# Transposed query and key operands in a two-layer attention kernel: made by the DMA engines, not by TensorE and ScalarE

## The chip, the cores and the metric

The kernel runs on one core of one Trainium2 chip. The metric is the device time of one execution in microseconds (us); the time before is the median of three runs. One further execution was recorded by the hardware profiler, and all rows below come from it.

## The reference, cut to what matters

Two transformer layers work on one sequence of 2048 tokens with 128 channels and 16 heads of 8 channels. Layer 0 adds causal attention and a routed mixture of 16 experts with four routing rounds. Layer 1 adds two attentions (one with a single key and value head shared by all 16 query heads, one with a key and value head for each) and a small gated mixture of four experts. What matters here is the attention:

```python
scores = jnp.einsum('bhtd,bhsd->bhts', q, k) / jnp.sqrt(jnp.float32(D))
scores = jnp.where(causal[None, None], -jnp.inf, scores)
att = jax.nn.softmax(scores, axis=-1)
y = jnp.einsum('bhts,bhsd->bhtd', att, v)
```

The first is computed for 16 heads three times over: once in layer 0, twice in layer 1.

## The kernel before

The heads are worked on in groups of four. Layer 0 has the groups 0 to 3, layer 1 the groups 4 to 11, so there are 12 in all. The 2048 tokens are 16 tiles of 128, or 4 chunks of 512 tokens.

**Operands.** Query and key values in float32 are split into three bfloat16 parts each and packed into 64 columns a head (`pack`, L464 and L467): `qtok` and `ktok` have tokens on the partitions and 4 heads x 64 columns a tile. There is one such pair; it is packed by GpSimd for most groups (`pool_qk`), by VectorE for groups 0 and 4. The matrix products need the 64 columns on the partitions. So for each chunk and each of K and Q, `turn` (L591, TensorE) transposes eight 128x128 bfloat16 blocks into the PSUM bank `misc`, and `read_turn` (L969, ScalarE) copies that bank into `kT` or `qT`. A group has eight such turns, the kernel 96. `qT` and `kT` exist twice, for groups of even and odd number; each holds two pairs of heads (index a) by 2048 tokens.

**Order of work.** A group needs 40 steps, and at every step two things are done for two different groups. For the later group (gb) four score units are computed in query-major order (`scores`, L646), one a head, up to 512 keys wide; VectorE takes the maximum of each row of each unit (L1169, or L1165 on the causal diagonal). Row maxima become two more rows of `qT`: TensorE transposes them (`turn_max`, L601), ScalarE copies them (L974), and SyncE moves them with four small DMAs (`max_to`, L391). For the group before it (ga) the scores are computed again in key-major order (`scores_t`, L621, with the mask by L625 and L628 on the diagonal), ScalarE takes the exponential (L989), and TensorE multiplies by the values in float32 (`weigh`, L660). `turn_out` (L609) transposes results. One pass over the 40 steps is called an iteration here; in it a third group (gt) may be packed.

**Where the turns stand.** `TURN_AT` puts the turns of chunks 1 to 3 of gb at steps 0, 1, 6, 7, 17 and 18, and `TURN_NEXT_AT` puts those of chunk 0 of gt at steps 32 and 33. Steps are cut into chunks of 4, 8, 12 and 16 steps; the last four steps of each chunk are on the diagonal. Score units go to the PSUM banks `sq0`, `sq1` and, where no transposes pass through it, `misc`.

**Outside the iterations.** Group 0's score steps are done without a ga, spread over waits for transfers in layer 0's expert rounds (`WINDOWS`): steps 0 to 7 in the gather of round 1, 8 to 15 in the scatter of round 2, 16 to 23 in its gather, 24 to 31 and 32 to 39 in round 3. Group 4's are done at the entry of layer 1, beside a projection (L744, L751). In the gathers GpSimd issues 16 indirect DMAs (L515) and VectorE scales what has landed (L1385), a quarter at a time, between two steps each.

**Queues.** SyncE (SP) issues the loads, the DMAs of the expert rounds and `max_to`, in program order. GpSimd packs group g only once `turned` says that all turns of the group before are done.

## Time and profile before

| | |
|---|---|
| median of 3 runs | 2064.86 us (2064.35 to 2065.09) |
| the profiled execution | 2068.54 us |
| its span in the trace | 2065.9 us |
| TensorE busy | 1745.8 us, 85% |
| VectorE busy | 1394.3 us, 67% |
| ScalarE busy | 1169.3 us, 57% |
| mean granted TensorE clock | 0.89 |

In the rows below PE is TensorE's matrix multiply, PEld its weight load, DVE VectorE, ACT ScalarE, POOL GpSimd, SP SyncE. L591 is line 591 of the kernel before. Busy time is the union of an engine's instructions. Ten of the twelve iterations between 556 and 1877 us have both a ga and a gb; in the others only ga is left.

### The profile page before, as it was taken

The page shows a single profiled execution, that of the slowest core. Times are in us where ns is not written, and L with a number is a line of the kernel's source. Part 1 is how long each engine was busy: PE and PEld are TensorE (multiplying, and loading weights), DVE is VectorE, ACT ScalarE, POOL GpSimd, SP SyncE. Part 2 cuts the span into 40 slices and gives each one's busy share as a digit, 9 for nine tenths or more (in the row PEclk, how much of TensorE's full clock was granted, in tenths as well). Part 3 has the DMA queues.
Part 4 walks back from the last instruction along what each step waited for, and adds up shares of the span by engine and source line. Part 5 has one row for each costly group of instructions (what it writes and reads, how often), then busy time and mean ns, then how long its engine had stood idle before and what let it go on. Part 6 is the DMA issues. An engine that isn't in the chain of part 4 may idle for free.

```text
span 2065.9 us, 36437 instructions
## 1 busy us (share of the span) xinstructions
PE 1745.8 (85%) x13524; PEld 815.7 (39%) x13524; DVE 1394.3 (67%) x3656; ACT 1169.3 (57%) x1589; POOL 292.3 (14%) x330
## 2 busy tenths in 40 slices
PE   4853968769799999985689898999999999999798
PEld 3853936639333323223222233333333332323355
DVE  4534364473688888803768898888898989891322
ACT  2321413314377777795213777777777777778643
POOL 3033031240320100000040313010101101000000
PEclk8875957859799999998556999999999999999899
DMA  7211202102100000000000000000000000000000
GB/s 269 61 44 42 61 26 61 55 31 61 30 2 2 2 1 2 2 1 1 1 1 1 2 1 2 2 2 2 2 1 2 1 2 2 2 1 36 1 1 21
DMA packets 42060, 43.21 MB, mean 21 GB/s; under 512 B 4656, under 2 KB 37808, under 8 KB 40480
## 3 DMA queue, kind: packets, MB, share of 16 engines
q1 hardware_dynamic: 37280, 30.47, 4.6%
q0 software_dynamic: 4608, 10.43, 1.6%
q8 instruction: 111, 1.82, 0.4%
q14 instruction: 61, 0.50, 0.1%
HBM read 25.09 MB, written 15.40 MB: 20 GB/s over the span
## 4 chain that ended last, share of the span: by engine, by line
PE 64%; DVE 20%; issue 5%; ACT 4%; POOL 4%; DMA 2%; DVEq 0%; ACTq 0%; POOLq 0%
PE oacc L660 18%; PE sq L646 15%; DVE mpart L1169 9%; PE st L897 6%; PE sq L907 5%; DVE consts L1165 4%; PE st L621 3%; PE st L803 3%; POOL xs_dram L507 3%; PE misc L591 3%; ACT xT L989 2%; PE misc L646 2%; DVE masked L1165 2%; PE sq L813 1%; PE st L751 1%
## 5 line engine op out<-in xcount | busy, mean ns | idle before, releaser
L1169 DVE TENSOR_REDUCE mpart<-sq 128x1 f32<-128x512 f32 x972 | 629.2, 684 | 121.8 <-PE sq L646 95.3
L646 PE MATMUL sq<-big 64*128 64x512 bf16 (+3 forms) x1548 | 545.5, 385 | 106.9 <-DVE mpart L1169 63.1
L989 ACT ACTIVATE big<-st 128x1024 f32<-128x1024 f32 x480 | 429.8, 895 | 215.8 <-PE st L621 122.7
L660 PE MATMUL oacc<-big 128*32 128x512 f32 (+3 forms) x1920 | 446.1, 543 | 1.4 <-ACT big L980 1.4
L660 PE MATMUL oacc<-xT,big 128*32 128x512 f32 (+3 forms) x1920 | 446.1, 543 | 0.0
L989 ACT ACTIVATE xT<-st 128x1024 f32<-128x1024 f32 x480 | 429.3, 894 | 0.4
L621 PE MATMUL st<-big 64*128 64x512 bf16 (+3 forms) x1920 | 384.2, 350 | 28.1 <-ACT xT L989 18.6
L646 PEld LDWEIGHTS sq<-big 64*128 64x128 bf16 x1548 | 135.8, 94 | 601.9 <-DVE mpart L1169 426.7
L1165 DVE CUSTOM_DVE_ANT_0 consts<-sq,mask_row 128x384 bf16<-128x384 f32 (+3 forms) x576 | 265.6, 488 | 47.1 <-PE sq L646 36.3
L969 ACT ACTIVATE big<-misc 128x1024 bf16<-128x1024 bf16 x96 | 98.3, 1024 | 159.0 <-PE misc L591 159.0
L1068 ACT ACTIVATE y<-st 128x512 f32<-128x512 f32 x124 | 74.1, 597 | 169.1 <-PE st L897 169.1
L621 PEld LDWEIGHTS st<-big 64*128 64x128 bf16 x1920 | 103.4, 94 | 115.5 <-ACT big L989 56.8
L646 PE MATMUL misc<-big 64*128 64x512 bf16 (+3 forms) x372 | 138.0, 371 | 12.7 <-DVE mpart L1165 4.5
L897 PE MATMUL st<-big,y 128*128 128x128 f32 x992 | 140.2, 287 | 1.8 <-DVE big L1371 1.6
L897 PEld LDWEIGHTS st<-big,y 128*128 128x128 f32 x992 | 129.1, 203 | 2.6 <-DVE big L1371 2.1
L907 PE MATMUL sq<-big,y 128*128 x992 | 129.7, 275 | 0.0
L464 POOL CAST big<-big 128x512 bf16<-128x512 f32 x120 | 71.0, 621 | 402.0 <-PE misc L591 398.4
L1169 DVE TENSOR_REDUCE mpart<-misc 128x1 f32<-128x512 f32 x180 | 123.0, 683 | 3.2 <-PE sq L646 2.7
L907 PEld LDWEIGHTS sq<-big,y 128*128 128x128 f32 x992 | 120.2, 192 | 0.0
L628 PE MATMUL st<-bcon 64*128 64x128 bf16 x768 | 112.2, 219 | 0.0
L1369 DVE COPY y<-big 128x512 f32 x124 | 54.4, 439 | 82.3 <-PE st L897 76.7
L660 PEld LDWEIGHTS oacc<-big 128*32 128x32 f32 x1920 | 69.9, 108 | 99.3 <-issue 77.1
(203 smaller groups left out, 1845.6 us busy)
## 6 DMA issues: line engine op xcount, KB each, us to landing
big<-in_w SPq DMA_DIRECT2D x8, 1024.0 KB, 13.6
y<-xs_dram SPq DMA_DIRECT2D x28, 256.0 KB, 3.0
ys_dram<-big SPq DMA_DIRECT2D x28, 256.0 KB, 2.4
big<-big SPq DMA_DIRECT2D x192, 2.0 KB
xs_dram<-big POOLq DMA_DIRECT2D x1, 1984.0 KB, 13.4
big<-in_moe_w SPq DMA_DIRECT2D x1, 1728.0 KB, 6.9
x<-in_x SPq DMA_DIRECT2D x1, 1024.0 KB, 5.5
xs_dram<-xn,slot POOLq DMA_INDIRECT x64, 2.2
```

The costliest lines, as they stand in the source:

```text
L464: steps(eng.tensor_copy(dst[:, :, :, D * col:D * col + D], left))
L621: m = pe.matmul(st[a_][:, b, off:512], kT[gpar][rows[b], a_, tok(j)], qT[gpar][rows[b], a_, 512 * c + off:512 * c + 512], start=True, stop ...
L628: m = pe.matmul(st[a_][:, b, off:off + 128], eye64[rows[b], 0:128], mask64[rows[b], 0:128], start=False, stop=True)
L646: pe.matmul(o[:, 0:n], qT[gpar][rows, h // 2, tok(t)], kT[gpar][rows, h // 2, 512 * kc:512 * kc + n], start=True, stop=True).then_inc(sq_d ...
L660: m = pe.matmul(oacc[32 * h:32 * h + 32, off:512], vpad[gpar][:, j, h, :], probs[s % 2][h // 2][:, h % 2, off:512], start=(j == 0), stop=( ...
L897: m = pe.matmul(banks[2 + i % 2][:, tok(k)], w1s[:, i % 2, tok(k)], xsT[:, i % 2, :], start=True, stop=True)
L907: m = pe.matmul(sq[i % 2][:, 0:C], hT[:, i % 3, tok(k)], w2[:, bass.ds(e * FF + k * C, C)], start=(k == 0), stop=(k == KF - 1))
L969: act.activation(to[gpar][:, :, 512 * c:512 * c + 512], view, ACT.Copy).then_inc(turn_read, 1)
L989: act.activation(probs[s % 2][a_][:, :, off:512], st[a_][:, :, off:512], ACT.Exp)\
L1068: act.activation(hT[:, s % 3, :], banks[2 + s % 2], ACT.Silu).then_inc(silu_done, 1)
L1165: dve.tensor_tensor_reduce(masked[UNIT_BANK[HG * s + h]][:, 0:n], unit[:, 0:n], mask_row[:, 512 - n:512], 1.0, -3.0e38, ALU.add, ALU.max, ...
L1169: dve.tensor_reduce(m, unit[:, 0:n], AX.X, ALU.max).then_inc(max_done, 1)
```

## The change

`turn` on TensorE and `read_turn` on ScalarE are gone. SyncE issues two transposing DMAs a chunk instead, one for K and one for Q, each of 128 partitions x 1024 bfloat16 elements (256 KB) in SBUF and into SBUF: 8 a group, 96 in all. `qT` and `kT` get the layout tile, pair of heads, column (before: pair, token). A semaphore for each chunk says that its two transfers landed.

All eight of group gt are issued in the iteration in which gt is packed: chunk 0 to 3 at steps 28, 32, 36 and 39 of that iteration, after waits on `qk_packed` and on `scores_t` of ga, whose operands lie in the same buffers. The group's first use is step 0 of the next iteration. For groups 0 and 4 all eight are issued at once, before their first step; for group 1 all at once after the last expert tile. `max_to` writes in the new layout. The steps at which `misc` is kept free of score units are fewer (`MISC_STEPS`).

```diff
-TURN_AT = {0: (1, "K"), 1: (1, "Q"), 6: (2, "K"), 7: (2, "Q"), 17: (3, "K"), 18: (3, "Q")}
-TURN_NEXT_AT = {32: (0, "K"), 33: (0, "Q")}
+TURN_AT = {28: 0, 32: 1, 36: 2, 39: 3}
...
-TURN_STEPS = {*TURN_AT, *TURN_NEXT_AT, *MAX_AT, *OUT_AT, MAX_LAST_AT, OUT_LAST_AT}
+MISC_STEPS = {*MAX_AT, *OUT_AT, MAX_LAST_AT, OUT_LAST_AT}
...
-            return part(T).bitcast(BF16).rearrange("p (a t) -> p a t", a=2)
+            return part(T).bitcast(BF16).rearrange("p (t a k) -> p t a k", a=2, k=P)
...
+        def turn(sp, g, par, c):
+
+            for dst, src in ((kT, ktok), (qT, qtok)):
+                sp.dma_start_transpose(dst[par][:, 4 * c:4 * c + 4, :, :].rearrange("p t a k -> p (t a) k"),
+                                       src[:, 4 * c:4 * c + 4, :, :].rearrange("p t h r -> p (t h r)"))\
+                  .then_inc(turned[c], 16)
+
         def sp_attention(sp, gp, ga, gb, gt, par, slot0, part_=None):
...
-            for s in range(*(part_ or (0, NSTEP))):
+            lo, hi = part_ or (0, NSTEP)
+            if ga is None and lo == 0:
+                need(sp, st_done, 2 * NSTEP * gb)
+                sp.wait_ge(pads_set, 1)
+                sp.wait_ge(qk_packed, gb + 1)
+                for c in range(NCH):
+                    turn(sp, gb, pb, c)
+            if part_ == (NSTEP, NSTEP):
+                sp.wait_ge(down_done, NS * LAYERS)
+                sp.wait_ge(qk_packed, gt + 1)
+                for c in range(NCH):
+                    turn(sp, gt, 1 - pb, c)
+            for s in range(lo, hi):
...
+                if gt is not None and s in TURN_AT:
+                    if s == min(TURN_AT):
+                        sp.wait_ge(qk_packed, gt + 1)
+                    if ga is not None:
+
+                        sp.wait_ge(st_done, 2 * NSTEP * ga + 2 * (CHUNK_START[3] + 4 * TURN_AT[s] + 4))
+                    turn(sp, gt, gt % 2 if ga is None else par, TURN_AT[s])
...
-                sp.dma_start(qT[par][row:row + 2, h // 2, 512 * c:512 * c + 512],
-                             mT[c % 2][2 * h:2 * h + 2, :]).then_inc(m_loaded[c], 16)
+                sp.dma_start(qT[par][row:row + 2, 4 * c:4 * c + 4, h // 2, :],
+                             mT[c % 2][2 * h:2 * h + 2, :].rearrange("e (t k) -> e t k", k=P))\
+                  .then_inc(m_loaded[c], 16)
...
-            need(pool, turned, 8 * g)
+            for c in range(NCH):
+                need(pool, turned[c], 32 * g)
...
-                    m = pe.matmul(st[a_][:, b, off:512], kT[gpar][rows[b], a_, tok(j)],
-                                  qT[gpar][rows[b], a_, 512 * c + off:512 * c + 512], start=True, stop=j < 4 * c)
+                    m = pe.matmul(st[a_][:, b, off:512], kT[gpar][rows[b], j, a_, :],
+                                  qT[gpar][rows[b], 4 * c + off // P:4 * c + 4, a_, :], start=True, stop=j < 4 * c)
...
-                    pe.wait_ge(turn_read, 8 * g + 2 * c + 2)
+                    pe.wait_ge(turned[c], 32 * (g + 1))
...
-                pe.matmul(o[:, 0:n], qT[gpar][rows, h // 2, tok(t)], kT[gpar][rows, h // 2, 512 * kc:512 * kc + n],
+                pe.matmul(o[:, 0:n], qT[gpar][rows, t, h // 2, :], kT[gpar][rows, 4 * kc:4 * kc + n // P, h // 2, :],
```

## Rows read from the trace of the kernel before

**Rows 1.** The page, part 1: busy time, share of the span, instructions.
```profile
PE 1745.8 (85%) x13524; PEld 815.7 (39%) x13524; DVE 1394.3 (67%) x3656; ACT 1169.3 (57%) x1589; POOL 292.3 (14%) x330
```

**Rows 2.** The page, part 4: the chain that ended last, by engine.
```profile
PE 64%; DVE 20%; issue 5%; ACT 4%; POOL 4%; DMA 2%; DVEq 0%; ACTq 0%; POOLq 0%
```

**Rows 3.** Windows: two iterations, layer 1's entry (start:end, length, PE PEld DVE ACT POOL, clock).
```profile
555.93:661.50 105.57, 98.50 (x854) 33.07 (x853) 92.20 (x241) 77.03 (x95) 12.33 (x17) 0.99 0.01 1
...
1470.40:1575.56 105.16, 98.21 (x869) 33.46 (x869) 93.43 (x246) 78.40 (x97) 12.34 (x17) 1.00 0.01 2
...
1000.00:1050.00 50.00, 41.37 (x115) 13.44 (x115) 32.56 (x88) 9.54 (x16) 0.00 (x0) 0.50 0.00 1
```

**Rows 4.** Windows: single steps, from one first L660 to the next.
```profile
1481.87:1484.35 2.48, 2.39 (x17) 0.47 (x16) 2.48 (x5) 1.93 (x3) 0.00 (x0) 1.00 0.00 0
1484.35:1487.71 3.36, 3.09 (x26) 1.01 (x25) 3.18 (x6) 2.49 (x4) 0.00 (x0) 1.00 0.00 0
1487.71:1491.07 3.36, 3.18 (x34) 1.38 (x33) 2.58 (x5) 2.86 (x4) 1.35 (x3) 1.00 0.00 0
1491.07:1493.56 2.49, 2.41 (x26) 0.90 (x25) 1.89 (x4) 2.28 (x4) 2.35 (x4) 1.00 0.02 7
1535.70:1538.15 2.45, 2.31 (x26) 0.97 (x25) 2.45 (x9) 1.54 (x4) 0.00 (x0) 1.00 0.00 0
1538.15:1540.13 1.98, 1.79 (x25) 0.83 (x24) 1.94 (x9) 0.94 (x3) 0.00 (x0) 1.00 0.02 4
1543.90:1547.03 3.13, 2.97 (x34) 1.42 (x33) 2.83 (x11) 2.42 (x4) 0.00 (x0) 1.00 0.00 0
1547.03:1549.64 2.61, 2.40 (x33) 1.24 (x32) 1.93 (x9) 1.75 (x3) 0.00 (x0) 1.00 0.00 0
```

**Rows 5.** The page, part 5: ScalarE's copies of turned blocks.
```profile
L969 ACT ACTIVATE big<-misc 128x1024 bf16<-128x1024 bf16 x96 | 98.3, 1024 | 159.0 <-PE misc L591 159.0
```

**Rows 6.** Timeline, GpSimd: first and last row of packing one group (us, duration).
```profile
1489.71 1.74 POOL L464 CAST big<-big 128x512 bf16<-128x512 f32 x3 [51.96 <-PE misc L591]
...
1501.42 0.66 POOL L464 CAST big<-big 128x512 bf16<-128x512 f32 x1
```

**Rows 7.** Timeline, entry of layer 1, group 4's score steps.
```profile
982.67 0.58 PE L591 MATMUL misc<-bcon,big 128*128 128x128 bf16 x4 [9.29 <-DVEq L1415]
...
992.95 0.69 DVE L1165 CUSTOM_DVE_ANT_0 masked<-misc,mask_row 128x512 bf16<-128x512 f32 x1 [0.26 <-DVE y L1237]
...
1003.64 0.61 PE L646 MATMUL sq<-big 64*128 64x512 bf16 x2
...
1015.50 0.69 DVE L1169 TENSOR_REDUCE mpart<-sq 128x1 f32<-128x512 f32 x1 [0.82 <-PE sq L646]
```

**Rows 8.** Timeline, gather of round 1, group 0's steps 0 to 7.
```profile
253.43 0.28 PE L591 MATMUL misc<-bcon,big 128*128 128x128 bf16 x2 [0.37 <-ACT big L1074]
...
256.99 0.37 PE L646 MATMUL misc<-big 64*128 64x512 bf16 x1 [1.21 <-ACT big L969]
...
272.45 0.61 PE L646 MATMUL sq<-big 64*128 64x512 bf16 x2
...
288.96 0.28 DVE L1385 TENSOR_SCALAR xn<-xn,wtop 128x128 f32<-128x128 f32 x1
```

**Rows 9.** Timeline, gather of round 2 (step 18) and start of the iterations.
```profile
403.23 1.04 PE L591 MATMUL misc<-bcon,big 128*128 128x128 bf16 x8
...
552.68 2.24 DVE L1393 TENSOR_TENSOR x<-x,xn 128x2048 f32<-128x2048 f32 x1
```

**Rows 10.** The page, part 6: DMA issues, KB each, us from issue to landing.
```profile
ys_dram<-big SPq DMA_DIRECT2D x28, 256.0 KB, 2.4
...
xs_dram<-xn,slot POOLq DMA_INDIRECT x64, 2.2
```

**Rows 11.** Lines by form, TensorE: matrix products with moving operands whole and in pieces.
```profile
L865 PE MATMUL st<-ohb,bcon 128*128 128x240 bf16 x3 | 1.2, 407 | 0.0
...
L862 PE MATMUL st<-ohb,bcon 128*128 128x256 bf16 x3 | 1.1, 374 | 0.0
```

More of the change, by code:

```diff
@@ L298, in build @@
         qk_packed, v_packed = sem("qk_packed"), sem("v_packed")
-        turned, turn_read = sem("turned"), sem("turn_read")
+        turned = [sem(f"turned{c}") for c in range(NCH)]
         m_loaded = [sem(f"m_loaded{c}") for c in range(NCH)]
@@ L440, in _ @@
                 fill(sp_attention, sp, l, "gather")
+            sp_attention(sp, None, None, 0, 1, 0, -GL, (NSTEP, NSTEP))
             bodies(sp, sp_attention, *L0)
@@ L470, in pool_qk @@
         def pool_qk(pool, steps, g, slot_):
-            need(pool, turned, 8 * g)
+            for c in range(NCH):
+                need(pool, turned[c], 32 * g)
             steps.sync()
@@ L581, in attn_pe @@
             pb = nxt(ga, par, gb) if gb is not None else None
-            def turn(g, c, kind):
-                n = 8 * g + 2 * c + (kind == "Q")
-                take_misc(pe, (turn_read, n + 1))
-                need(pe, qk_packed, g + 1)
-                view = misc[:, :].bitcast(BF16).rearrange("p (a t) -> p a t", a=2)
-                src = ktok if kind == "K" else qtok
-                for a_ in range(2):
-                    for t in range(4):
-                        m = pe.transpose(view[:, a_, tok(t)],
-                                         src[:, 4 * c + t, 2 * a_:2 * a_ + 2, :].rearrange("p h r -> p (h r)"),
-                                         identb)
-                m.then_inc(turned, 1)
             def turn_max(g, c):
@@ L669, in attn_pe @@
                 return
-            if isinstance(ga, int) and ga == 0:
-                prev[:] = [(turn_read, 8 * gb + 2)]
-            elif ga is not None:
+            if ga is not None:
                 prev[:] = [(max_done, HG * NSTEP * ga + (LAST_SPARE + 1))]
             lo, hi = part_ or (0, NSTEP)
-            if ga is None and lo == 0:
-                turn(gb, 0, "K")
-                turn(gb, 0, "Q")
             for s in range(lo, hi):
@@ L693, in attn_pe @@
                     scores(gb, pb, s, next(units))
-                if gb is not None and s in TURN_AT:
-                    turn(gb, *TURN_AT[s])
                 if gb is not None and s in MAX_AT:
@@ L703, in attn_pe @@
                     turn_out(gp, NCH - 1)
-                if gt is not None and s in TURN_NEXT_AT:
-                    turn(gt, *TURN_NEXT_AT[s])
                 if ga is None and gb == GL and s in UNIT_AT:
@@ L722, in attn_pe @@
                     project[name](n, sq[n % 2]).then_inc(done[name], 1)
-            if ga is None and part_ == (NSTEP, NSTEP):
-                turn(gt, 0, "K")
-                turn(gt, 0, "Q")
             if ga is None and lo in (NSTEP, 0) and hi == NSTEP:
@@ L962, in attn_act @@
             pb = nxt(ga, par, gb) if gb is not None else None
-            def read_turn(g, gpar, c, kind):
-                n = 8 * g + 2 * c + (kind == "Q")
-                act.wait_ge(turned, n + 1)
-                view = misc[:, :].bitcast(BF16).rearrange("p (a t) -> p a t", a=2)
-                to = kT if kind == "K" else qT
-                act.activation(to[gpar][:, :, 512 * c:512 * c + 512], view, ACT.Copy).then_inc(turn_read, 1)
             def read_max(g, c):
@@ L1009, in attn_act @@
                     read_out(gp, NCH - 1)
-                if gb is not None and u in TURN_AT:
-                    read_turn(gb, pb, *TURN_AT[u])
                 if gb is not None and u in MAX_AT:
@@ L1017, in attn_act @@
                     read_out(ga, CHUNK_END.index(u))
-                if gt is not None and u in TURN_NEXT_AT:
-                    read_turn(gt, 1 - pb, *TURN_NEXT_AT[u])
                 if ga is None and gb == GL and u in UNIT_AT:
```

12 lines of the change are left out of this document (2 added, 10 removed).

## The prediction, made before the changed kernel ran

> **What bounds the kernel now.** I read the page first: TensorE is busy for 85% of the span, VectorE for 67%, ScalarE for 57% [rows 1], and the chain of work that ended last runs through TensorE for 64% and through VectorE for 20% [rows 2]. Such averages mix stages, so the next view was the table of windows, one window for an iteration. An iteration in layer 0 and one in the middle of layer 1 both last 105 us, with TensorE busy for 98 us, VectorE for 92 to 93 us, ScalarE for 77 to 78 us, at full clock (the first two of [rows 3]). Ten iterations of this kind are half of the kernel. There TensorE binds, and VectorE stands close behind it.
>
> Then I cut an iteration into its steps. A full step without a turn takes 2.48 us, and VectorE is busy through all of it (the first of [rows 4]). Cut in the same way, the six steps 26 to 31 all have this length, so both engines can hold the pace. Steps 17 and 18, each with one turn, take 3.36 us (the second and third of [rows 4]). On the diagonal a step of the kind of step 0 takes 2.45 us without a turn (step 36) and 3.13 with one; of the kind of step 1, 1.98 (step 37) and 2.61 (the last four of [rows 4]). This difference is the price of a turn on the path: it holds eight transposes, the drain around them and the exponential that is late because ScalarE first copies the bank for 1.02 us [rows 5].
>
> **What the removed turns give, iterations.** Six of an iteration's eight turns stand in full steps: 6 x (3.36 - 2.49) = 5.2 us. Step 0 gives 3.13 - 2.45 = 0.68, step 1 gives 2.61 - 1.98 = 0.63. Together 6.5 us. Eight iterations have all eight turns; two (before the last group of each layer) lack those of steps 32 and 33, 1.7 us less. That is 8 x 6.5 + 2 x 4.8 = 62 us (76 of 96 turns).
>
> Is there room on VectorE? The iteration would last 105.2 - 6.5 = 98.7 us against 93.4 us of VectorE work [rows 3], but its slack is used unevenly. In step 19, after the two turns, it is busy for only 1.89 of 2.49 us [rows 4]: the turns let it run ahead. Without them it enters the diagonal steps, where it binds (2.45 of 2.45), less far ahead. I take 0.2 us an iteration off for that, 2 us in all; the bound is 0.6 us an iteration. So 60 us. ScalarE loses 8 x 1.02 us of 78 and was not late but for the copies. The larger freedom of the bank `misc` is worth nothing I can see, since steps with three banks already run at 2.48 us.
>
> **Entry of layer 1.** Group 4's steps run without ga, most of the time at the lower of TensorE's two clock levels, 1.2 of 2.4 GHz (the last of [rows 3]), and a turn shows as a gap on VectorE, 0.82 us at 1015.50 [rows 7]. There are eight such turns (steps 0, 1, 6, 7, 17, 18, 32, 33), 0.5 to 0.9 each: 6 us. The two turns before step 0 start at 982.67, and VectorE is not free for scores until 992.95 [rows 7], so they cost nothing now. In their place come two transfers with 10.3 us of cover.
>
> **Group 0.** In the gather of round 1 the two turns hold the first score from 253.43 to 256.99 [rows 8]. Two transfers come in their place, with hardly any cover; a landing in 3.5 us would be even. Of the turns at steps 0, 1, 6 and 7, about 1 us each at 1.2 GHz, the first two end where the gather is awaited anyway, and the last two end in VectorE's last quarter at 288.96 [rows 8]: 2 us gained, of which I give 1 back for transfers later than 3.5 us. In the gather of round 2, the turn at step 17 lies beside a wait for the gather; that at step 18 (1.04 us, [rows 9]) is on the path: 1 us. Group 1's two turns before its first step end beside VectorE's addition of 2.24 us at 552.68 [rows 9]: 0 to 0.5.
>
> **The added transfers.** No row shows a transposing DMA, so I call its time in the queue T and bound it. From below by a plain transfer of the same 256 KB, 2.4 us to landing; from above by eight 128x128 blocks each at the landing time of a small indirect DMA, 8 x 2.2 = 17.6 us [rows 10]. I take T = 3 us, nearest to the plain row, as size and memory are the same and DMA queues are at 1% share [rows 3]. What hides it: chunk 0 is issued at step 28 and wanted at step 0 of the next iteration, 12 steps later; the others' pairs are wanted at steps 4, 12 and 24, that is 16, 24 and 36 steps after step 28. By the mean new step, 98.7 / 40 = 2.47 us, these are 30, 39, 59 and 89 us; with the shorter diagonal steps counted where they stand I get 28, 37, 57 and 87, and use those. They queue one behind the other, so 2T, 4T, 6T and 8T stand against those times: the iterations bear T up to 9.3 us. For group 4, 2T stands against 10.3 us, and 4T against 982.67 to 1003.64, 21 us [rows 7]: T up to 5.1. For group 0, 4T stands against 253.43 to 272.45, 19 us [rows 8]: T up to 4.8 for chunk 1, and 1.8 for chunk 0, which is the 1 us just given back. Behind the waiting SyncE stand only later transposes and `max_to`, whose rows are wanted some 20 steps later, and the final loads.
>
> GpSimd's packing now waits for the landing of chunk 3 of the group before, instead of for its turn at step 18. It takes 12.4 us, from 1489.71 to 1502.08 [rows 6]. Started at the beginning of an iteration it is over by step 6, before SyncE wants it at step 28, some 70 us in. So it moves off no path.
>
> The Trainium skill speaks against the change here. Its page "VectorE: DVE Perf Modes", section "The three transpose paths", gives 1309 ns for a 128x128 bfloat16 block by the DMA crossbar against 390 ns on TensorE; no row here shows either alone, and by it the result would be that of rival B. The Trainium skill's page "DMA: Bandwidth & Descriptors", section "Latency and other measured facts", gives 261 GB/s for a transposing DMA, by which the 256 KB would be an estimated 1.0 us of movement and the sum would stay as it is.
>
> **Layout.** Moving operands now come in pieces of 128 columns with gaps. The nearest rows: a product of 240 columns in 15 pieces takes 407 ns, one of 256 contiguous columns 374 ns [rows 11]. By columns at that clock 240 should take about 361, so 15 pieces cost at most 46 ns, 3 ns each. Eight matmuls a step with three more pieces each would be 0.07 us a step, 2.9 us an iteration, 29 us in all, if it were throughput and not latency. From below 0. I take 0, since those pieces are eight times shorter.
>
> **The sum.** On the profiled execution's own time: 2068.5 - 60 - 6 - 1 - 1 - 0.5 = 2000.0. That execution was 3.7 us above the median of the runs shown, so the forecast for the median is 1996 us. Doubtful terms: VectorE's slack 0 to 6 us, entry 5 to 7, layout 0 to 29, group 0 -3 to +2. The clock at layer 1's entry is half for most of 100 us; less idle time could bring the full one earlier (gain of up to 10 us) as well as fewer matmuls could keep it away.
>
> **Rivals.** (A) The transfers are slow enough to show only where they have little cover, T from 5 to 9 us. At T = 8 group 0's chunk 1 is 4 x 8 - 19 = 13 us late and group 4's 32 - 21 = 11 us; the steps in between are not saved twice, so 1996 + 24 + 1 = about 2021 us. For it: all eight of those groups are issued at once, and in the gather they share the engines with 16 indirect DMAs. Against it: plain transfers of this size land in 2.4 us.
>
> (B) The blocks are moved one after another and the queue becomes the bound: the other side. An iteration can't be shorter than the packing plus eight transfers, 12.4 + 8T, as there is one `qtok` and one `ktok`. This binds from T = 10.8 on and is longer than today's 105.2 us from T = 11.6 on; chunks 1 and 2 begin to be late from T = 9.3. At T = 10 they are 3 us late in an iteration, so 3 of the 6.3 us a time are left, 32 us, while the two groups without cover lose 40 - 19 = 21 and 40 - 21 = 19 us: from there on the kernel is slower than before. At T = 12 an iteration is 108.4 us, 3.2 more than now, nine times 29 us, and those groups lose 29 + 27 = 56 us, less some 5 us of turns still saved there: 2065 + 29 + 56 - 5 = 2145 us. At the upper bound, T = 17.6, an iteration is 153 us and the kernel near 2600. For it: no row shows that eight blocks of one transfer move at once. Against it: the plain rows.
>
> By the Trainium skill's 1309 ns a block (the page "VectorE: DVE Perf Modes", as above), eight in a row are an estimated 10.5 us, which by B's own steps is about 2090 us.
>
> (C) VectorE takes over fully. If the whole bound of 0.6 us an iteration and the layout's cost came together, 1996 + 4 + 29 = 2029 us. For it: no idle time of VectorE in full steps [rows 4]. Against it: 93.4 of 98.7 us.
>
> **How the numbers follow.** Forecast 0.62, A 0.15, C 0.10, B 0.11, and 0.02 that the kernel stays within 0.2% by some mixture of losses. A measurement of this kernel can tell a change from about 0.2%, 4 us, on. The forecast's own doubtful terms reach from 1984 to 2008; with A and C the range is 1984 to 2032, which leaves B out. It is 36 us wide on the slow side because the layout's bound and A's lie there. Faster: 0.62 + 0.15 + 0.10 = 0.87; same 0.02; slower 0.11.
>
> **What would show it.** Right: steps 6, 7, 17, 18, 32 and 33 at 2.5 us; iterations at 98.7 to 99 us with VectorE busy for 93; TensorE waiting nowhere for `turned` but before group 0's first score; GpSimd packing at the start of an iteration. Wrong: a wait of TensorE for a DMA at steps 0, 4, 12 or 24 of an iteration (B), the same only around 255 to 275 and 985 to 1005 us (A), matmuls of L621 and L646 longer than 0.35 and 0.39 us, or full steps without misc work above 2.5 us (C).

## The result, and the profile after

The changed kernel runs in 1989.44 us (median of 4 runs, 1987.38 to 1993.79), the kernel before, on the same chip, in 2064.98 (4 runs, 2064.35 to 2069.64). The ratio is 0.9632, with a 95% interval of 0.961 to 0.9654: 3.7% faster. The forecast was 1996 us. The profiled execution took 1990.66 us, its span is 1988.9; the span before was 2065.9, so the trace has to account for 77.0 us.

The page first: busy time by engine (part 1), the chain that ended last (part 4), three lines of the costliest groups (part 5: busy time, mean ns of one, idle time just before) and the issues of transposing DMAs (part 6: count, median us to landing).

```profile
PE 1679.6 (84%) x12756; PEld 760.0 (38%) x12756; DVE 1385.7 (70%) x3656; ACT 1079.7 (54%) x1493; POOL 294.4 (15%) x330
...
PE 62%; DVE 21%; issue 5%; ACT 4%; POOL 4%; DMA 2%; DVEq 0%; POOLq 0%; ACTq 0%
...
L662 PE MATMUL sq<-big 64*128 64x512 bf16 (+3 forms) x1404 | 490.5, 386 | 70.6 <-DVE mpart L1154 41.7
...
L637 PE MATMUL st<-big 64*128 64x512 bf16 (+3 forms) x1920 | 386.3, 351 | 24.3 <-ACT xT L984 16.4
...
L662 PE MATMUL misc<-big 64*128 64x512 bf16 (+3 forms) x516 | 198.1, 384 | 44.1 <-DVE mpart L1150 15.5
...
big<-big SPq DMA_TRANSPOSE x96, 3.2
```

Against [rows 1] TensorE lost 66 us of work and 768 instructions (96 turns x 8 transposes), ScalarE 90 us and 96 copies. L662 is the old L646, L637 the old L621: their matmuls take 386 and 351 ns. The line with `misc` counts score units that lie in that bank: 516. It turns out to be the most telling line of the page. Here is the same line of the kernel before:

```profile
L646 PE MATMUL misc<-big 64*128 64x512 bf16 (+3 forms) x372 | 138.0, 371 | 12.7 <-DVE mpart L1165 4.5
```

Next the windows of the changed kernel: the first iteration, one in the middle of layer 1, its steps 17, 18 and 23, and the entry of layer 1 (start:end, length, busy PE PEld DVE ACT POOL, clock, DMA share, GB/s).

```profile
557.78:657.40 99.62, 94.71 (x796) 29.75 (x797) 92.14 (x245) 70.01 (x87) 5.02 (x7) 0.97 0.12 23
1391.94:1489.86 97.92, 92.45 (x802) 29.21 (x801) 92.34 (x247) 71.12 (x89) 12.28 (x17) 1.00 0.12 23
1434.72:1437.21 2.49, 2.40 (x18) 0.48 (x17) 2.49 (x5) 1.94 (x3) 0.00 (x0) 1.00 0.00 0
1437.21:1439.69 2.48, 2.48 (x25) 0.83 (x24) 2.48 (x5) 1.84 (x3) 0.00 (x0) 1.00 0.03 7
1448.14:1450.29 2.15, 1.84 (x18) 0.51 (x18) 1.84 (x12) 2.15 (x4) 0.00 (x0) 1.00 0.00 0
...
853.28:1086.31 233.03, 180.33 (x952) 57.00 (x952) 122.75 (x328) 97.50 (x148) 21.74 (x27) 0.70 0.10 19
```

Steps 17 and 18 fell from 3.36 us each [rows 4] to 2.49 and 2.48, as forecast, and the DMA engines are busy for 12% of an iteration instead of 1%. Iterations start (first weighing of step 0) at 557.78 and end with the last of the ten at 1784.12. In the kernel before these points are 555.93 and 1859.2, so the 77.0 us divide like this:

| stretch | before | after | gained | forecast |
|---|---|---|---|---|
| start to first iteration | 555.9 | 557.8 | -1.9 | 2.5 |
| three iterations of layer 0 | 316.9 | 295.5 | 21.4 | 60 for all ten |
| rest of layer 0, entry of layer 1 | 243.2 | 233.0 | 10.1 | 6 |
| seven iterations of layer 1 | 743.2 | 697.8 | 45.4 | (above) |
| the rest | 206.7 | 204.8 | 1.9 | 0 |

By this table I had been right. The experiments show that I was right about how far the steps would fall and wrong about what they had paid for.

### The profile page after: what moved, and what is told of

The parts are those of the page before. It is cut to its first block, busy times and chain, and to the rows that moved or that the text cites. A ratio compares the mean times of both kernels' runs of the same rounds, so it can differ in the third digit from the quotient of the medians.

```text
span 1988.9 us, 34831 instructions
## 1 busy us (share of the span) xinstructions
PE 1679.6 (84%) x12756; PEld 760.0 (38%) x12756; DVE 1385.7 (70%) x3656; ACT 1079.7 (54%) x1493; POOL 294.4 (15%) x330
## 4 chain that ended last, share of the span: by engine, by line
PE 62%; DVE 21%; issue 5%; ACT 4%; POOL 4%; DMA 2%; DVEq 0%; POOLq 0%; ACTq 0%
PE oacc L676 18%; PE sq L662 12%; DVE mpart L1154 9%; PE st L901 6%; PE sq L911 5%; DVE consts L1150 4%; PE st L637 4%; PE misc L662 4%; PE st L807 3%; POOL xs_dram L536 3%; ACT xT L984 3%; DVE masked L1150 2%; PE sq L817 1%; PE st L755 1%; POOL xn L544 1%
## 5 line engine op out<-in xcount | busy, mean ns | idle before, releaser
L1154 DVE TENSOR_REDUCE mpart<-sq 128x1 f32<-128x512 f32 x876 | 569.7, 683 | 69.6 <-PE sq L662 54.8
L662 PE MATMUL sq<-big 64*128 64x512 bf16 (+3 forms) x1404 | 490.5, 386 | 70.6 <-DVE mpart L1154 41.7
L637 PE MATMUL st<-big 64*128 64x512 bf16 (+3 forms) x1920 | 386.3, 351 | 24.3 <-ACT xT L984 16.4
L662 PEld LDWEIGHTS sq<-big 64*128 64x128 bf16 x1404 | 119.9, 94 | 522.1 <-DVE mpart L1154 387.4
L1150 DVE CUSTOM_DVE_ANT_0 consts<-sq,mask_row 128x128 bf16<-128x128 f32 (+3 forms) x528 | 239.2, 478 | 29.6 <-PE sq L662 16.0
L662 PE MATMUL misc<-big 64*128 64x512 bf16 (+3 forms) x516 | 198.1, 384 | 44.1 <-DVE mpart L1150 15.5
L1154 DVE TENSOR_REDUCE mpart<-misc 128x1 f32<-128x512 f32 x276 | 188.3, 682 | 6.1 <-PE sq L662 5.4
L637 PEld LDWEIGHTS st<-big 64*128 64x128 bf16 x1920 | 102.3, 94 | 109.2 <-ACT big L984 55.4
L1150 DVE CUSTOM_DVE_ANT_0 masked<-misc,mask_row 128x512 bf16<-128x512 f32 (+3 forms) x240 | 121.7, 507 | 20.1 <-PE sq L662 13.1
L662 PEld LDWEIGHTS misc<-big 64*128 64x128 bf16 x516 | 48.6, 94 | 200.4 <-DVE mpart L1154 105.1
L514 POOL COPY big<-big 128x512 f32<-128x512 f32 x12 | 7.4, 624 | 780.9 <-PE oacc L676 578.0
```

Of the source, the lines that this page charges most:

```text
L637: m = pe.matmul(st[a_][:, b, off:512], kT[gpar][rows[b], j, a_, :], qT[gpar][rows[b], 4 * c + off // P:4 * c + 4, a_, :], start=True, stop ...
L662: pe.matmul(o[:, 0:n], qT[gpar][rows, t, h // 2, :], kT[gpar][rows, 4 * kc:4 * kc + n // P, h // 2, :], start=True, stop=True).then_inc(sq ...
L1150: dve.tensor_tensor_reduce(masked[UNIT_BANK[HG * s + h]][:, 0:n], unit[:, 0:n], mask_row[:, 512 - n:512], 1.0, -3.0e38, ALU.add, ALU.max, ...
L1154: dve.tensor_reduce(m, unit[:, 0:n], AX.X, ALU.max).then_inc(max_done, 1)
```

## The experiments

All medians and ratios are against the kernel before on the same chip. Since that kernel's median was 2065 to 2072.5 us from one group of runs to the next, what is compared between groups is the ratio, 0.1% being 2.1 us. Each kernel has one trace; a stretch outside the iterations differs by some 2 us between traces of kernels that do the same there.

**Does the freed bank matter?** The cut into steps held something that the forecast lacked: step 23 had fallen from 3.06 us to 2.15, step 3 had risen from 2.67 to 2.91. To tell whether GpSimd's packing or the bank rotation did that, the changed kernel was given back only the reservation of `misc`. Step 23 of the kernel before:

```profile
1499.52:1502.58 3.06, 1.96 (x18) 0.56 (x17) 2.75 (x11) 3.06 (x5) 2.42 (x4) 1.00 0.00 0
```

```diff
+OLD_TURNS = {0: (1, 0), 1: (1, 1), 6: (2, 0), 7: (2, 1), 17: (3, 0), 18: (3, 1), 32: (0, 0), 33: (0, 1)}
-MISC_STEPS = {*MAX_AT, *OUT_AT, MAX_LAST_AT, OUT_LAST_AT}
+MISC_STEPS = {*OLD_TURNS, *MAX_AT, *OUT_AT, MAX_LAST_AT, OUT_LAST_AT}
```

> The changed kernel, but the bank misc is kept free of score units at the eight old turn steps (0, 1, 6, 7, 17, 18, 32, 33) as well, so every score unit lies in the bank that it had before the change. It asks where the 0.67 us an iteration come from that the forecast did not have (step 23 went from 3.06 to 2.15 us, step 3 from 2.67 to 2.91). Theory P, the place of GpSimd's packing (before, it ran beside the VectorE cast at the end of step 23, 0.68 us instead of 0.18 us): no change from the changed kernel, 1989 us, step 23 stays at 2.15 us. Rival B, the bank rotation that the freed bank allows: step 23 is back at 3.06 us, ten times 0.9 us, about 1998 us.

Measured: 2049.48 us, ratio 0.9902 (0.9885 to 0.9918). Both expectations missed by far. With no transpose on TensorE and no copy on ScalarE, 2.7% of the 3.7% is gone, only because some score units may not use the bank. Here are its windows, the iteration and steps 17, 18 and 23:

```profile
1435.47:1538.10 102.63, 94.91 (x802) 29.71 (x801) 92.33 (x247) 71.61 (x89) 12.33 (x17) 1.00 0.12 22
1480.15:1483.24 3.09, 2.90 (x18) 0.57 (x17) 3.09 (x6) 2.07 (x4) 0.00 (x0) 1.00 0.00 0
1483.24:1486.32 3.08, 2.60 (x25) 0.86 (x25) 2.48 (x5) 2.19 (x4) 0.00 (x0) 1.00 0.02 5
1494.77:1497.33 2.56, 1.96 (x18) 0.56 (x17) 2.25 (x11) 2.56 (x4) 0.00 (x0) 1.00 0.00 0
```

A step in which nothing is turned takes 3.09 instead of 2.49 us: 0.60 of the 0.87 us that I had called the price of a turn.

The trace of the kernel before had held this control all along. In the last iteration of each layer that has a gb there is no further group to turn at steps 32 and 33, but the bank is kept free there by the same rule. These are steps 31 to 34 of the last iteration of layer 1 with a gb, with no L591 and no L969 in them:

```profile
1837.39:1839.88 2.49, 2.40 (x18) 0.48 (x17) 2.49 (x5) 1.94 (x3) 0.00 (x0) 1.00 0.00 0
1839.88:1842.96 3.08, 2.90 (x18) 0.56 (x17) 3.08 (x6) 2.06 (x4) 0.00 (x0) 1.00 0.00 0
1842.96:1846.04 3.08, 2.51 (x17) 0.47 (x16) 2.48 (x5) 2.27 (x4) 0.00 (x0) 1.00 0.00 0
1846.04:1848.53 2.49, 2.49 (x26) 0.84 (x25) 1.89 (x4) 1.51 (x2) 0.00 (x0) 1.00 0.00 0
```

Steps 32 and 33 without a turn take 3.08 us, not 2.49.

How it comes about is seen in the timeline of step 18 in the run with the bank kept, VectorE's maxima (L1155) and TensorE's score units (L663), with the idle time before them in brackets:

```profile
1484.23 0.39 PE L663 MATMUL sq<-big 64*128 64x512 bf16 x2
...
1484.66 2.48 DVE L1155 TENSOR_REDUCE mpart<-sq 128x1 f32<-128x512 f32 x4 [0.60 <-PE sq L663]
1485.41 0.39 PE L663 MATMUL sq<-big 64*128 64x512 bf16 x1 [0.48 <-DVE mpart L1155]
1485.41 0.60 PE L638 MATMUL st<-big 64*128 64x512 bf16 x2
```

With two banks VectorE waits for TensorE (0.60 us) and then TensorE for VectorE (0.48 us), and L638, whose product ScalarE wants, stands in TensorE's order behind the waiting score unit. Two engines that need nearly the same time for a step hand each other two banks with no slack between them; the third is that slack.

The number of banks in a step does not say it yet: all four score units of step 19 lie in `sq0` and `sq1`, in this kernel and in the one before, and it takes 2.49 us [rows 4]. A window from weighing to weighing holds the last score unit of its step and the first three of the next. `UNIT_BANK` in the kernel gives the bank of each. A full step with nothing else in `misc` takes 2.49 us where those three all go into banks last used three or more units before, and some 3.09 where one of them goes into the bank used two units before; the last unit of the step itself may do so for nothing. In one iteration of each kernel of this study, cut into steps, the only exception is step 14 of the kernel with each transpose done four times (below), which stands behind a long wait and takes 2.63 us.

Outside the iterations the bank counts as well: the stretch from the last iteration of layer 0 to the first of layer 1 takes 241.94 us here (873.18 to 1115.12), against 233.03 with the bank free and 243.15 before.

**TensorE's share.** Next, on top of the kept bank, the eight transposes alone:

```diff
+            def idle_turn(c):
+                for s_, v in prev:
+                    need(pe, s_, v)
+                prev[:] = []
+                view = misc[:, :].bitcast(BF16).rearrange("p (a t) -> p a t", a=2)
+                for a_ in range(2):
+                    for t in range(4):
+                        pe.transpose(view[:, a_, tok(t)], kT[pb][:, t, a_, :], identb)
```

> The changed kernel with TensorE's share of the old turns put back and nothing else: at the old turn steps of the ten iterations (76 places) eight 128x128 bfloat16 transposes into misc, whose result nobody reads, with misc kept free there as before; no copies on ScalarE. It splits the price of a turn, 0.87 us in a full step. Theory T: the price is TensorE's own time, since TensorE binds: most of the 62 us come back, 2035 to 2050 us, turn steps at 3.1 to 3.4 us. Rival S: half or more of the price is the exponential that is late behind ScalarE's copy: here at most 30 us come back, under 2020 us.

Measured: 2068.07 us, ratio 0.999 (0.9979 to 1.0002), above the ranges of both theories. Its iteration and its steps 17 and 18:

```profile
1439.70:1545.12 105.42, 98.23 (x865) 33.48 (x865) 93.71 (x247) 71.04 (x89) 12.25 (x17) 1.00 0.11 22
1486.08:1489.44 3.36, 3.09 (x25) 1.01 (x25) 3.17 (x6) 1.94 (x3) 0.00 (x0) 1.00 0.02 5
1489.44:1492.80 3.36, 3.18 (x33) 1.38 (x33) 2.58 (x5) 1.85 (x3) 0.00 (x0) 1.00 0.00 0
```

The turn steps are back at 3.36 us, [rows 4] to the hundredth, without a single copy. This kernel also keeps the bank, which the expectation had not split off, and that is why the ranges missed. Against the kernel with the bank kept alone, the transposes cost 0.27 us a step and 0.88% in all, 18 us.

**ScalarE's share.** The copies alone, on top of the kept bank. They read SBUF, where the old ones read the bank, and wait for no transpose:

```diff
+                        act.activation(oT[{0: 0, 6: 1, 17: 0, 32: 1}[u - i]].bitcast(BF16).rearrange("p (t a k) -> p t a k", a=2, k=P),
+                                       kT[pb][:, 0:4, :, :], ACT.Copy).then_inc(idle_read, 1)
```

> The changed kernel with ScalarE's share of the old turns put back and nothing else: at the same 76 places a copy of 128x1024 bfloat16 into a buffer that nobody reads at that time (from SBUF, where the old one read PSUM), with misc kept free as before; no transposes. Theory T: ScalarE has 0.5 us to spare in a full step (busy 1.93 of 2.48), the copy takes 1.02 us, so what shows is at most 0.5 us a full step and probably much less as the slack of two steps is shared: 0 to 20 us, under 2010 us. Rival S: 30 us or more, over 2020 us.

Measured: 2049.49 us, ratio 0.9905 (0.9889 to 0.9922). By the number alone this would be rival S, over 2020 us; but it is the same as with the bank kept and no copies. Steps 17 and 18 last as long as there, though ScalarE works for 3.0 instead of 2.1 to 2.2 us of them:

```profile
1476.85:1479.93 3.08, 2.90 (x17) 0.56 (x17) 3.08 (x6) 3.00 (x5) 0.00 (x0) 1.00 0.00 0
1479.93:1483.02 3.09, 2.61 (x26) 0.87 (x25) 2.49 (x5) 3.03 (x5) 0.00 (x0) 1.00 0.02 5
```

The copies cost nothing on the path. The kernel before says the same of the real ones: with bank, transposes and copies its turn steps take 3.36 us, and the run with bank and transposes alone has 3.36 too. Both of my theories on a turn's parts looked at the work and not at the room that the work took.

**Layout.** The kernel before, with `qT` and `kT` tile-major and nothing else:

```diff
-            return part(T).bitcast(BF16).rearrange("p (a t) -> p a t", a=2)
+            return part(T).bitcast(BF16).rearrange("p (t a k) -> p t a k", a=2, k=P)
...
-                        m = pe.transpose(view[:, a_, tok(t)],
+                        m = pe.transpose(view[:, t, a_, :],
```

> The kernel before with only the layout of the change: qT and kT are tile, pair of heads, column; the turns stay on TensorE and ScalarE and write into it. Theory (layout costs nothing, as the forecast took it): within 3 us of the kernel before. Rival C of the forecast (moving operands in pieces cost): up to 29 us more, over 2080 us.

Measured: 2068.24 us against 2067.92, ratio 1.0004 (0.9989 to 1.0019). Nothing, as taken.

**Could the bank have been freed without the DMAs?** I made two tries on the kernel before. First, `misc` not kept free at the turn steps, so that turns and score units wait for each other instead:

```diff
-TURN_STEPS = {*TURN_AT, *TURN_NEXT_AT, *MAX_AT, *OUT_AT, MAX_LAST_AT, OUT_LAST_AT}
+TURN_STEPS = {*MAX_AT, *OUT_AT, MAX_LAST_AT, OUT_LAST_AT}
```

> The kernel before the change with misc no longer kept free around its eight turn steps; score units rotate through all three banks there, and a turn waits until the unit in misc has been read, the next unit until the copy has been made. Theory R in its strong form (the rule that kept the bank free cost more than waiting for it): faster than before, 2010 to 2050 us. Rival W (whoever sends a turn through the bank pays for the bank, by rule or by wait): 2060 to 2090 us, so that only moving the turns elsewhere frees the bank.

Measured: 2129.4 us, ratio 1.0286 (1.0247 to 1.0324), worse than either. There are 516 score units in `misc` here as in the changed kernel, but they wait behind ScalarE's copy (lines of TensorE: busy time, mean ns, idle time before, what ended it):

```profile
L646 PE MATMUL misc<-big 64*128 64x512 bf16 (+3 forms) x516 | 197.3, 382 | 82.0 <-ACT big L969 59.7 <-DVE mpart L1165 14.1 <-DVE mpart L1169 3.0
```

So whoever sends a turn through the bank pays for it, by rule or by wait, and paying by rule is the cheaper way. It also means that the 0.60 and the 0.27 us are shares in this order, the bank first: with the turns on TensorE the bank can't be had for itself. The second try lets the last unit after a turn step use the bank again.

```diff
-        _clear = (_s not in TURN_STEPS or _h <= 1) and (_s - 1 not in TURN_STEPS or _h >= 4)
+        _clear = (_s not in TURN_STEPS or _h <= 1) and (_s - 1 not in TURN_STEPS or _h >= 3)
```

> The kernel before the change, turns on TensorE and copies on ScalarE as they were; only the rule that keeps the bank misc free around a step with transposes is shortened by one unit: the last of the four score units of the following step may use misc again. Theory R (most of the change's gain was the bank, not the transposes): a part of the 60 us that the bank is worth shows without any transposing DMA; a quarter to a half of it, 2035 to 2060 us against 2066 to 2070. Rival W (the bank must be free all that time, since the transposes hold it): nothing or a loss, 2066 us or more.

> The changed kernel with the same shortening at the eight steps that still send transposes through misc (steps 2 to 5, 12, 13, 24, 25: 3.1 to 3.4 us where a full step without them takes 2.49): the last unit of the following step may use misc again. Theory R: these steps pay 0.6 us each for the bank; a quarter to a half of 10 iterations x 7 x 0.6 = 42 us comes back, 1968 to 1980 us. Rival W: no change, 1989 us, or more.

Measured: 0.9987 (0.9971 to 1.0003) for the kernel before, 0.9635 (0.9594 to 0.9676) for the changed one: nothing, twice. The units in `misc` went from 372 to 384 and from 516 to 516, so the edit moved the rotation about and gave hardly any unit more room; theory R was not tested by it. But it shows what step 23 had been. Here is the step in the kernel before and in the changed one, each with this edit:

```profile
1501.58:1503.72 2.14, 1.83 (x17) 0.51 (x17) 1.84 (x9) 2.14 (x4) 2.00 (x4) 1.00 0.00 0
...
1447.12:1449.68 2.56, 1.97 (x18) 0.56 (x17) 2.25 (x11) 2.56 (x4) 0.00 (x0) 1.00 0.00 0
```

Step 23 takes 2.14 us with the turns in place and 2.56 with the bank freed, the other way round than without the edit. No turn stands near it. What decides is where the rotation happens to be: whether the third unit of step 24 goes into the bank used two units before.

**Taking a further user out of the bank.** If room in the bank is what pays, the row maxima, which also pass through `misc`, should pay as well. SyncE turns them here, from a padded copy of `mtok`; `turn_max` and `read_max` are gone.

```diff
-MISC_STEPS = {*MAX_AT, *OUT_AT, MAX_LAST_AT, OUT_LAST_AT}
+MISC_STEPS = {*OUT_AT, OUT_LAST_AT}
...
-            sp.wait_ge(mT_read, 4 * g + c + 1)
+            sp.wait_ge(negm_ready, 4 * g + c + 1)
+            need(sp, m_loaded[(c - 2) % NCH], 64 * (g + 1) if c >= 2 else 64 * g)
+            sp.dma_start_transpose(mT[c % 2].rearrange("p (t k) -> p t k", k=P),
+                                   mtok_pad[:, c % 2, :, :].rearrange("p t k -> p (t k)")).then_inc(mT_in[c % 2], 16)
+            sp.wait_ge(mT_in[c % 2], 32 * g + 16 * (c // 2 + 1))
```

> The changed kernel, with the transposes of the row maxima taken out of misc too: SyncE turns them by one transposing DMA a chunk (from a padded copy of mtok into mT, 128x512 bfloat16), waits for it, and issues max_to; the four transposes on TensorE and the copy on ScalarE are gone, and misc is kept free at steps 3, 5, 13 and 25 only. Theory R (who leaves the bank gives the time back): steps 4, 12 and 24 fall from 3.12 us to about 2.5, step 2 stays, 1.9 us an iteration, 19 us for ten and some 2 for groups 0 and 4: 1966 to 1974 us. Rival W: the results' transposes of the next step (5, 13, 25) hold the bank anyway, and these steps take longer by what the others gain: 1985 us or more. Rival L: the rows come late because SyncE waits for a landing ahead of them: a wait of TensorE for a DMA, over 1989 us.

Measured: 1972.08 us, ratio 0.954 (0.9519 to 0.9561), 0.92% below the changed kernel's ratio, 19 us. Steps 4 and 12 fell from 3.12 us to 2.49. Step 24 kept 3.09, which I had not expected, and step 2 gave 0.34. Steps 12 and 24:

```profile
1407.36:1409.85 2.49, 2.45 (x18) 0.55 (x17) 2.29 (x5) 2.49 (x3) 0.00 (x0) 1.00 0.30 59
...
1436.27:1439.36 3.09, 2.46 (x18) 0.56 (x17) 2.91 (x6) 3.09 (x4) 0.00 (x0) 1.00 0.22 42
```

This edit takes the work away together with the bank's user, so by itself it does not tell them apart, but step 24 does: its transposes and its copy are gone too, and it is 0.03 us shorter. By `UNIT_BANK` the third unit of step 25 still goes into the bank used two units before; behind steps 4 and 12 no unit does so any more. The bank is worth the 0.6 us, the work 0.03. By the two traces the ten iterations gave 19.3 us (3.7 of them in one, which had lost time at a lower clock in the changed kernel, see the end), and groups 0 and 4 outside them nothing that stands out from a scatter of 2 us a stretch. The iteration, once more:

```profile
1379.23:1475.82 96.59, 89.90 (x785) 28.26 (x785) 92.28 (x247) 68.97 (x85) 12.26 (x17) 1.00 0.17 28
```

**Where GpSimd packs.** The changed kernel, with packing back at its old time:

```diff
+            if not isinstance(g, int) or g > 0:
+                pool.wait_ge(sq_done, HG * NSTEP * (g - 1) + 76)
```

> The changed kernel, but GpSimd begins to pack a group only when the score units of step 18 have been issued, as it did before the change; the transposing DMAs stay at steps 28 to 39. Theory P (place of the packing): step 23 back at about 3.06 us and step 3 at 2.67 us, 10 x 0.67 = 7 us more, about 1996 us. Rival B (bank rotation): no change, 1989 us, step 23 at 2.15 us.

Measured: 1989.45 us, ratio 0.9617 (0.9597 to 0.9637), which doesn't differ from the changed kernel's. The mechanism is there all the same, one step later than expected: in the four middle iterations of layer 1 step 24 takes 3.81 us instead of 3.12, and step 3 is back at 2.67 from 2.91 to 3.30. The two nearly cancel (98.37 us an iteration against 97.9 to 98.3). In the timeline the cast at the end of a chunk lies beside a GpSimd instruction; first the kernel before, then this one:

```profile
1500.20 1.16 POOL L467 TENSOR_TENSOR big<-big 128x512 f32<-128x512 f32 x1
...
1500.71 0.68 DVE L1122 CAST mtok<-negm 128x16 bf16<-128x16 f32 x1
```

```profile
1445.76 1.16 POOL L495 TENSOR_TENSOR big<-big 128x512 f32<-128x512 f32 x1
1445.78 1.17 DVE L1109 CAST mtok<-negm 128x16 bf16<-128x16 f32 x1
```

In the changed kernel the same cast has no GpSimd work beside it and takes 0.18 us:

```profile
1449.34 0.18 DVE L1107 CAST mtok<-negm 128x16 bf16<-128x16 f32 x1
```

In both other cases it ends within 0.03 us of the end of GpSimd's instruction, however much of that is still to run. The Trainium skill says of VectorE and GpSimd that their shared port pair is a lock, held for the full instruction (page "SBUF — State Buffer", section "Terms"); these rows agree. Step 23 before (3.06 us) is thus 2.15 of its own, 0.41 of the rotation (2.56 with the old one) and 0.50 of this.

Holding the packing back until step 13 and the head norms until step 4, where neither lies beside a chunk's end:

```diff
+                pool.wait_ge(sq_done, HG * NSTEP * (g - 1) + 56)
...
+                    if gb is not None:
+                        pool.wait_ge(sq_done, HG * NSTEP * gb + 20)
```

> The changed kernel, with GpSimd's packing of an iteration held back until the score units of step 13 are issued, and its head norms in the first two iterations of layer 1 until those of step 4, so that neither lies beside the VectorE casts at the end of a chunk (steps 3, 11, 23, 39). Theory P: step 3 falls from 2.91 to 2.67 us in ten iterations (2.4 us), and the second iteration of layer 1 loses its 3.81 us step 0 and with it the stretch at the lower clock behind it (106.2 to about 101 us): 1980 to 1986 us. Rival: the norms slow VectorE wherever they lie, and the clock falls all the same: 1987 us or more.

Measured: 1984.98 us, ratio 0.9604 (0.9583 to 0.9625), in which the interval of the changed kernel's ratio overlaps. By the trace, step 3 takes 2.67 us in place of 2.91, and the second iteration of layer 1 took 102.39 us in place of 106.23. Of these 3.84 us the norms are shown to be the cause of 1.4: step 0 takes 2.45 us here, but 3.80 or 3.81 in the changed kernel and in the one with packing at step 18. The latter took 103.33 us for the iteration with the norms in their old place, so the rest, in steps at a lower clock (see the end), is not shown to be theirs.

**How slow might the transposes have been?** Each pair done four times, one after the landing of the other:

```diff
+            for i in range(4):
+                if i:
+                    sp.wait_ge(turned[c], 128 * g + 32 * i)
```

> The changed kernel with every pair of transposing DMAs done four times, each pair after the one before it has landed, so that a chunk takes four times as long (a pair lands in about 3.7 us: 15 us a chunk, 60 us a group, in the forecast's terms T = 7.5 us). By the forecast's cover the iterations bear T up to 9.3 us: no step of an iteration changes. Group 0 and group 4 have cover for T = 4.8 and 5.1 only: group 0's first score comes 11 us later and its chunk 1 about 11 us too late, group 4's chunk 1 about 9 us: together 15 to 30 us more, 2005 to 2020 us. Rival: if the transposes disturb other work (SBUF ports, DMA queues) the iterations grow too, over 2025 us.

Measured: 2103.2 us, ratio 1.0162 (1.013 to 1.0195), slower than before the change. The two exposed places behave as said, at the upper end: the first iteration starts at 570.11, 12.3 us later, and the stretch at layer 1's entry takes 250.8 us, 17.8 more. What I had excluded happened as well, and it costs more: iterations in layer 1 take 105 to 107 us, the ten together 69 us more than in the changed kernel. Cut into steps, one of them lasts 10.14 us instead of 3.39, step 13, and its timeline shows why (ScalarE's copy of the maxima, L972; SyncE's small DMAs of `max_to`, L419):

```profile
1489.61 7.23 SPq L365 DMA_TRANSPOSE big<-big  x4
...
1496.88 7.31 SPq L419 DMA_DIRECT2D big<-big  x11
...
1500.70 0.59 ACT L972 ACTIVATE big<-misc 8x512 bf16<-8x512 bf16 x1 [7.96 <-DMA big<-big]
...
1501.34 1.11 PE L628 MATMUL misc<-consts,big 128*128 128x128 f32 x4 [5.79 <-ACT big L972]
```

`max_to` stands behind the transposes on SyncE. `mT` has two buffers, so `read_max` of chunk 1 waits until the rows of the last chunk of the group before have been moved, and TensorE waits for `read_max`. The eight transposes of a group last from 1533.47 to about 1601 here, 68 us or T = 8.5 us, and come some 7 us late, so by my estimate this chain bears T up to about (68 - 7) / 8 = 7.6 us, not 9.3. The rival, that the transposes disturb other work, is not borne out: that iteration is 6.7 us longer than the changed kernel's, and step 13 alone is 6.75 longer.

**Both gains together.** The maxima by DMA, and packing and norms held back:

> Both edits that gained on the changed kernel, together: the row maxima turned by SyncE's transposing DMAs (it gave 17 us), and GpSimd's packing held back to step 13 and its head norms to step 4 (4.5 us). Theory P and R, which act at different steps: the gains add, 1966 to 1969 us. Rival: in the kernel with the maxima moved, VectorE's casts no longer stand in a place where GpSimd's work delays anything, and the second edit gives nothing: 1971 to 1973 us.

Measured: 1963.6 us (1963.15 to 1964.08) against 2072.51, ratio 0.9481 (0.9458 to 0.9504), the fastest kernel of the study: 5.2% below the kernel before, 1.5% below the changed one by the ratios. It is faster than both expectations. The second edit gave 8.5 us on top of the first by the medians (12 by the ratios), not 4.5: by the traces 4.8 in the ten iterations, of which 2.8 in the second of layer 1, and 3.8 in the stretch at layer 1's entry, where traces scatter by 2. Its iterations take 96.04 us.

## Why the prediction came out right, point by point

**The price of a turn on the path**: the difference of steps was right, 6.5 us an iteration; the turn steps fell by 0.69 + 0.63 + 6 x 0.87 = 6.5 us, as forecast. The explanation with it was wrong. "It holds eight transposes, the drain around them and the exponential that is late because ScalarE first copies the bank": by the experiments 0.60 us of the 0.87 is the bank, 0.27 TensorE's transposes, and ScalarE's copy nothing. The number survived because a difference between two steps of one trace contains all that tells them apart, the reservation too, named or not, and because the change happened to drop the reservation with the turns. That second part was luck, since the forecast put it at nothing.

The same error stands in the term for the two iterations that lack the turns of steps 32 and 33. I took 1.7 us less for each; but those steps took 3.08 us before, so only 0.56 was missing, and these two iterations gave 6.4 us each (0.4 of it in step 23), not 4.8.

**"The larger freedom of the bank `misc` is worth nothing I can see"**: this is the step that failed. It is worth 2.7 of the 3.7%, some 56 us (4 of them the turn of luck in step 23). I argued from steps with three banks, which run at 2.48 us; that shows what such a step takes, not what one takes whose bank comes back after two units. The turn steps were those, and I had booked their 0.60 us to the turn. Had the change kept the reservation, my forecast would still have been 1996 us, and the chip would have shown some 2045 (0.9902 of 2065).

**VectorE's slack, 0.2 us an iteration off**: wrong, though small. I had taken VectorE's 1.89 us in step 19 for a sign that the turns let it run ahead. The run with the bank kept shows the same 1.89 us without a turn, so it is the pattern of two banks; with three VectorE is busy through the 2.49 us there and nothing comes late. The term should have been 0, and 2 us came back.

**Full iterations**: 98.7 to 99 us forecast, 97.92 measured. The rest is step 23, 0.91 us less, and step 3, 0.24 us more. 0.41 of the first is the rotation, which came to stand better there by chance, and 0.50 is GpSimd's packing, which "moves off no path" in the forecast: it moved off one, as the end of chunk 2, with VectorE's casts in it, is on the path. Ten iterations gained 66.8 us against 60.

**Entry of layer 1, 6 us**: measured 10.1, but one trace is a weak measure here. The kernels that keep the bank after the change (three traces) take 240.1 to 241.9 us for this stretch, those that free it and leave the maxima on TensorE (four with normal transposes) 233.0 to 235.3. So the bank is worth 5 to 9 us, most of what was gained. I had counted eight gaps on VectorE, one a turn, and had booked them to the turns. The transfers ahead of step 0 are hidden as said: they are issued from 960.63 on, the first score is there at 965.35, and VectorE, busy until then with work of its own, takes its first maximum at 970.95.

**The transfers, T = 3 us**: twice what was measured, in a term that was hidden anyway. These two rows, from SyncE's queue and TensorE at group 0, show it.

```profile
255.97 12.28 SPq L362 DMA_TRANSPOSE big<-big  x8
...
260.69 0.58 PE L662 MATMUL misc<-big 64*128 64x512 bf16 x1 [5.53 <-DMA big<-big]
```

Eight are issued and landed within 12.28 us, so in a row they take some 1.5 us each, though from issue to landing one takes 3.2 us (median of the 96). My lower bound of 2.4 us was a time to landing and I used it as an interval in the queue; these are two quantities, and the queue's is the one that multiplies. Rivals A and B, from T = 5 on, were far away. At group 0 the first scores waited 5.2 us (255.49 to 260.69), where the two turns had taken 3.56 [rows 8], and the stage as a whole came out even: 40.9 us before and after, against 1 us of gain forecast.

The Trainium skill's 1309 ns for a 128x128 block by the crossbar (page "VectorE: DVE Perf Modes", section "The three transpose paths") can't be multiplied by eight, as rival B did with it: here eight blocks of one transfer take 1.5 us in the queue, 0.19 us a block. The time of one block alone no run here shows.

**Start of the iterations, +0.5**: they began 1.9 us later; 2.1 of that was there at group 0's first step (255.49 against 253.43), ahead of anything that the change touches. I take it for scatter, since in the traces with packing at step 18 and with the shortened rule they began at 553.91 and 554.91.

**Layout, 0**: right, shown by the run with the layout alone, and by 386 and 351 ns a matmul against 385 and 350 before.

**Bounds of T in the iterations, 9.3**: wrong, 7.6 by the run with four transposes each. I had looked for who waits for the transposes and for the rows, and not for who waits for the buffer that the rows are taken from.

## What to carry to other kernels

A step's excess over its neighbours is the price of everything that is special about it, the buffers that are kept free for it included; before booking it to the instructions that one sees there, look after how many units each buffer comes back, in that step and in its neighbours, and look in the same trace for a place where the buffer is kept and the work is missing. Where two engines pass tiles to and fro at nearly equal pace, an intruder in their buffers can cost more than the time it works, so look for what else goes through the same bank and move that too. And a transfer has two prices, the time to landing, which cover hides once, and the interval in its queue, which multiplies; take both for whatever is queued behind it, down to the buffers that its followers would free.

## What the runs showed of the hardware that I had not expected

- A transposing DMA of 128x1024 bfloat16 inside SBUF costs about 1.5 us in a queue of such and 3.2 us to landing, and 96 of them under the matrix products leave the steps at 2.48 to 2.49 us: no disturbance is to be seen, at 12% of the DMA engines' time.
- A PSUM bank that comes back after two units instead of three costs 0.6 us of a 2.5 us step in which TensorE and VectorE hand it to each other; eight transposes on TensorE cost 0.27 us there, and a ScalarE copy of 1 us nothing.
- A VectorE cast of 128x16 elements in SBUF, 0.18 us by itself, took 0.68 and 1.17 us beside a GpSimd TENSOR_TENSOR of 1.16 us and ended within 0.03 us of it.
- TensorE's granted clock fell in the second iteration of layer 1 in the changed kernel, where the kernel before had 1.00 throughout. The windows of steps 1 to 3:

```profile
1191.33:1193.74 2.41, 2.41 (x25) 1.16 (x24) 2.05 (x11) 0.86 (x3) 2.33 (x2) 0.62 0.00 0
1193.74:1196.77 3.03, 3.03 (x21) 1.10 (x20) 1.69 (x10) 1.20 (x3) 1.42 (x3) 0.50 0.00 0
1196.77:1200.21 3.44, 3.01 (x21) 1.34 (x20) 2.19 (x9) 2.92 (x4) 0.00 (x0) 0.72 0.03 7
```

A value of 0.50 is 1.2 of 2.4 GHz. Just before, TensorE had been idle for about 1 us of a 3.81 us step, while VectorE's casts lay beside GpSimd's norms. That iteration saved only 2.8 us against the kernel before. The idle time of that step alone does not bring the lower clock about: with packing at step 18, step 0 of the same iteration takes 3.80 us with TensorE busy for 2.77, as here, and the three steps behind it run at 1.00 (0.98 over the iteration, where the changed kernel has 0.95). What does stays open.
